# Making every second selection matrix of an edge sum on the vector engine

## The chip, the cores and the metric

The kernel runs on one core of a Trainium2 chip. The metric is the device time of one execution in microseconds (us), as the median of several runs. The core's engines are named as in the profile: PE (TensorE, matrix products; PEld is its loading of the stationary operand), DVE (VectorE), ACT (ScalarE), POOL (GpSimd) and SP (SyncE, here a pure controller of transfers).

## The reference

One fused layer over 3125 nodes of 256 features and 50,000 edges:

```
gnn: support = segment_sum(w[:, None] * x[src], dst, 3125)
     h = relu(concat([x, support]) @ W + b)
mix: channel projection, batch norm, relu, a linear-attention mixture
     over q, k, v, divided by a row sum, projected back
out: residual, LayerNorm, then the top 2 of 8 experts (256 -> 1024 -> 256)
```

The edges come sorted by destination. The part that the change touches is `segment_sum`, the weighted sum of gathered rows by destination node.

## The kernel before

The nodes are cut into 25 tiles of T = 125. Since support is multiplied by W afterwards, the kernel first writes x times that part of W to `y_d` in device memory; its rows are what is gathered. The edge list is cut into 397 blocks of 128 edges. POOL fetches each by an indirect transfer (L560) into a ring of 16 blocks, two of which make a superblock. SP frees superblocks (L455) and announces those that have landed (L458).

A block is summed by destination with a matrix product: a *selection matrix* of 128 edges x 125 nodes, holding the edge's weight at its node and zero elsewhere, times the block of 128 x 256. The work is cut into 223 *units*, each of two such products into one of two PSUM buffers (L705, on PE). DVE adds the unit's sum to the accumulator of its tile (L1343). PE may begin unit u once the add of unit u-2 is done (`g_acc`).

A selection matrix is made in two steps. DVE compares the destination rows of eight blocks with the numbers 0 to 124 and writes eight one-hot matrices in bf16 with one operation (`hots`, L1317, 56 of them). ACT copies one of the eight, scaled by the edge weights, into one of eight f32 buffers `sel` (`select`, L939, 446 of them). ACT works three units (`AH` = 6 blocks) ahead of PE. `rowb` holds the rows in bf16, `wcols` the weights in f32, `iota` the numbers.

The units are interleaved by hand with other work; in every engine's program the order is fixed. Units 0 to 41 run beside 42 steps of the channel projection (L716 on PE, L945 on ACT, L1352 on DVE); then follows the batch norm, whose six wide Relu (L958) have selects between them; then 28 segments of the mixture with some 5.6 units each, among whose operations is a reciprocal of 125 x 512 (L1392 on DVE); then 16 units beside the residual and the LayerNorm. Units take the time from about 150 to 770 us. Behind them come the routing and the experts (L838, L848).

## Time and profile before

| what | us |
|---|---|
| median of 3 runs | 1251.29 |
| lowest and highest run | 1248.43, 1261.54 |
| the profiled execution | 1260.24 |
| its span, first to last instruction | 1258.4 |
| PE, DVE, ACT, POOL busy in it | 1012.5, 681.3, 598.2, 628.4 |

The profile shows one execution, which is 9 us longer than the median. Its times are read against its own 1260.24 us. "Busy" leaves out what an engine issues or waits for; idle time of an engine is put down to the event that ended it, by the semaphores. "Remote" is an event whose sender the profile does not see. A group like x892 counts trace records: a product of f32 has two of them.

### The profile page before, as it was taken

How to read it: one execution, taken by the hardware profiler on the slowest of the kernel's cores; microseconds unless marked ns; L12 is line 12 of the kernel's file. 1: busy time of each engine (PE TensorE's matmuls, PEld its weight loads, DVE VectorE, ACT ScalarE, POOL GpSimd, SP SyncE). 2: the span in 40 equal slices, each digit the busy share in tenths (PEclk: the TensorE clock that was granted, in tenths of full speed). 3: DMA queues.
4: the chain of work that ended last, by engine and by line, in shares of the span. 5: the costliest groups of instructions: out<-in, count | busy, mean ns of one | idle time of the engine just before them, and what ended most of it. 6: DMA issues, size and time to landing. Idle time of an engine off the chain costs nothing.

```text
span 1258.4 us, 21882 instructions
## 1 busy us (share of the span) xinstructions
PE 1012.5 (80%) x5493; PEld 823.1 (65%) x5494; DVE 681.3 (54%) x1493; ACT 598.2 (48%) x1559; POOL 628.4 (50%) x601
## 2 busy tenths in 40 slices
PE   3889688975677777677777648569999999999995
PEld 1456344554565666565665426468999999999995
DVE  8999834442555565565466259653444444444441
ACT  0535244549666676667566453223343343333331
POOL 2473376665665666666666654013433433433431
PEclk8889789997887788888897866579999999999998
DMA  7112222332222223222232354862222222222221
GB/s 157 34 31 85 59 88 88 91 90 85 88 87 85 84 86 93 84 89 87 86 92 83 93 174 187 282 203 56 35 42 34 35 42 34 34 42 34 35 41 18
DMA packets 53870, 103.07 MB, mean 82 GB/s; under 512 B 14924, under 2 KB 36241, under 8 KB 51613
## 3 DMA queue, kind: packets, MB, share of 16 engines
q0 software_dynamic: 30448, 67.69, 21.5%
q1 hardware_dynamic: 22408, 30.48, 7.8%
q10 hardware_dynamic: 932, 3.95, 0.9%
q8 instruction: 34, 0.56, 0.2%
q14 instruction: 48, 0.39, 0.1%
HBM read 83.96 MB, written 18.13 MB: 81 GB/s over the span
## 4 chain that ended last, share of the span: by engine, by line
PE 54%; DVE 13%; another core or an unknown queue 12%; issue 8%; ACT 7%; DMA 2%; SPq 1%; DVEq 1%; POOL 0%; ACTq 0%; POOLq 0%
PE ps L838 16%; PE ps L848 15%; PE ps L705 10%; PE ps L716 3%; ACT arena_e L939 3%; PE ps L753 3%; DVE arena_a L1262 2%; DVE arena_a L1256 2%; DVE arena_c L1343 1%; PE ps L784 1%; PE ps L828 1%; DMA x<-in_x 1%; PE ps L795 1%; PE ps L731 1%
## 5 line engine op out<-in xcount | busy, mean ns | idle before, releaser
L560 POOL DMA_INDIRECT arena_c<-y_d,arena_e x397 | 392.8, 990 | 213.9 <-SPq L455 104.5
L705 PE MATMUL ps<-arena_c,arena_e 128*125 x892 | 282.0, 453 | 154.6 <-ACT arena_e L939 56.4
L705 PEld LDWEIGHTS ps<-arena_c,arena_e 128*125 128x125 f32 x892 | 185.4, 223 | 232.9 <-issue 207.4
L939 ACT ACTIVATE arena_e<-arena_e 128x125 f32<-128x125 bf16 x446 | 202.2, 509 | 109.0 <-remote 53.1
L1343 DVE TENSOR_TENSOR arena_c<-arena_c,ps 125x256 f32 x223 | 92.8, 416 | 261.3 <-remote 127.5
L592 POOL DMA_INDIRECT out<-node,bn x56 | 100.9, 1801 | 248.9 <-DVE node L1626 224.5
L1065 ACT ACTIVATE arena_d<-ps,small 128x128 f32<-128x128 f32 x448 | 121.5, 382 | 181.2 <-PE ps L838 146.3
L848 PE MATMUL ps<-arena_c,arena_d 128*128 x896 | 204.2, 381 | 0.4 <-ACT arena_d L1065 0.4
L848 PEld LDWEIGHTS ps<-arena_c,arena_d 128*128 128x128 f32 x896 | 167.1, 191 | 21.4 <-issue 0.6
L838 PEld LDWEIGHTS ps<-node,arena_d 128*128 128x128 f32 x896 | 106.0, 194 | 2.6 <-DVE node L1618 1.2
L838 PE MATMUL ps<-node,arena_d 128*128 128x128 f32 x896 | 106.3, 278 | 0.8 <-DVE node L1618 0.8
L838 PEld LDWEIGHTS ps<-node,arena_e 128*128 128x128 f32 x896 | 104.4, 192 | 2.5 <-DVE node L1618 1.1
L838 PE MATMUL ps<-node,arena_e 128*128 128x128 f32 x896 | 104.7, 275 | 0.8 <-DVE node L1618 0.8
L1392 DVE RECIPROCAL arena_c<-arena_c 125x512 f32<-125x512 f32 x25 | 83.7, 3347 | 3.2 <-issue 3.2
L1631 DVE TENSOR_SCALAR arena_e<-arena_e 128x256 f32<-128x256 f32 x56 | 23.1, 413 | 108.2 <-DMA arena_e<-z_d,bn 108.2
L716 PE MATMUL ps<-arena_c,arena_d 128*128 128x500 f32 (+1 forms) x168 | 73.8, 563 | 6.0 <-DVEq L1311 6.0
L581 POOL DMA_INDIRECT arena_e<-z_d,bn x56 | 55.9, 999 | 25.5 <-issue 13.4
L1076 ACT ACTIVATE node<-ps,bn 128x256 f32<-128x256 f32 x56 | 26.5, 473 | 86.4 <-PE ps L848 86.4
L753 PE MATMUL ps<-arena_d 128*125 128x256 f32 x200 | 64.2, 479 | 0.0
L1626 DVE SCALAR_TENSOR_TENSOR node<-arena_a,bn,node 128x256 f32<-128x256 f32 x56 | 27.2, 485 | 64.1 <-ACT node L1076 63.3
L753 PEld LDWEIGHTS ps<-arena_d 128*125 128x125 f32 x200 | 49.8, 249 | 11.5
L1618 DVE TENSOR_SCALAR node<-ps,small 128x128 f32<-128x128 f32 x112 | 40.8, 406 | 28.2 <-PE ps L828 27.0
(344 smaller groups left out, 1349.3 us busy)
## 6 DMA issues: line engine op xcount, KB each, us to landing
arena_a<-in_W SPq DMA_DIRECT2D x8, 1024.0 KB, 12.3
arena_c<-y_d,arena_e POOLq DMA_INDIRECT x397
arena_c<-in_W SPq DMA_DIRECT2D x5, 1024.0 KB
arena_c<-in_W ACTq DMA_DIRECT2D x3, 1024.0 KB
x<-in_x SPq DMA_DIRECT2D x5, 560.0 KB
z_d<-x SPq DMA_DIRECT2D x5, 560.0 KB
out<-x SPq DMA_DIRECT2D x5, 560.0 KB
y_d<-arena_c SPq DMA_DIRECT2D x15, 125.0 KB
```

The costliest lines, as they stand in the source:

```text
L560: pool.indirect_dma_start(ring[:, b % GR, :], None, io["y_d"], bass.IndirectOffsetOnAxis(gix[:, at:at + 1], 0)).then_inc(gth[b % GR], 16)
L581: pool.indirect_dma_start(xsb[b % 4], None, io["z_d"], bass.IndirectOffsetOnAxis(fetch[:, b:b + 1], 0)).then_inc(xs_in[b % 4], 16)
L592: pool.indirect_dma_start(io["out"], bass.IndirectOffsetOnAxis(home[:, b:b + 1], 0), ysb[b % 2], None, compute_op=ALU.add, oob_is_err=True ...
L705: mm = nc.tensor.matmul(unit_sums(u), sel[(2 * u + j) % SR], ring[:, ds(at + j, 1), :].rearrange("p a c -> p (a c)"), start=(j == 0), stop ...
L716: mm = nc.tensor.matmul(ps[:, j, 0:w], wq[:, k, 128 * j:128 * j + 128], HT[:, k, i * TC:i * TC + w], start=(k == 0), stop=(k == 1))
L753: mm = nc.tensor.matmul(ps[0:T, 5, 0:C], oT[t % 2][:, k, :], wres[:, k, :], start=(k == 0), stop=(k == 3))
L838: mm = nc.tensor.matmul(psf[:, 1024 * s + 128 * j:1024 * s + 128 * j + 128], W1b[s][:, k, 128 * j:128 * j + 128], xeT[s][:, k, :], start=( ...
L848: mm = nc.tensor.matmul(out, gel[s][:, 128 * k:128 * k + 128], W2[:, ds(e, 1), k, :], start=(k == 0), stop=(k == 7))
L939: nc.scalar.activation(sel[b % SR], hot[b // 8 % 2][:, :, b % 8], ACT.Copy, scale=wcols[:, b:b + 1]).then_inc(selm, 1)
L1065: ins = nc.scalar.activation(gel[s % 2][:, 128 * j:128 * j + 128], psf[:, 1024 * (s % 2) + 128 * j:1024 * (s % 2) + 128 * j + 128], ACT.Ge ...
L1343: V.tensor_tensor(part, part, unit_sums(u), ALU.add).then_inc(g_acc, 1)
L1392: V.reciprocal(rden, den[t % 2]).then_inc(v_at, 1)
```

## The change

ACT makes the selection matrix of the first block of each unit only, 223 of them. The one-hots are made for these blocks alone, eight units at a time: 28 operations `hots` in place of 56, each reading every second element of `rowb`. The matrix of the second block is made by DVE in one operation, `select_odd`: `iota` compared with the edge's row, times the edge's weight, both as columns with one value for each partition. The rows come from a new tile `row_odd` in f32, filled by one operation at the start. The first three `select_odd` stand at the start, ahead of a bias operation, and each later one right behind an add: add u, then select_odd u+3. PE waits for both makers.

```diff
+        row_odd = ED[:, 2108:2108 + UP]
...
-                pe.wait_ge(selm, 2 * u + 2)
+                pe.wait_ge(selm, u + 1)
+                pe.wait_ge(sel_odd, u + 1)
...
             def select(b):
-                if b >= EN:
+                u = b // 2
+                if b >= EN or b % 2:
                     return
-                act.wait_ge(hot_ready, b // 8 + 1)
-                need(act, g_mm, (b - SR) // 2 + 1)
-                nc.scalar.activation(sel[b % SR], hot[b // 8 % 2][:, :, b % 8], ACT.Copy, scale=wcols[:, b:b + 1]).then_inc(selm, 1)
+                act.wait_ge(hot_ready, u // 8 + 1)
+                need(act, g_mm, u - SR // 2 + 1)
+                nc.scalar.activation(sel[b % SR], hot[u // 8 % 2][:, :, u % 8], ACT.Copy, scale=wcols[:, b:b + 1]).then_inc(selm, 1)
...
+            V.tensor_tensor(row_odd, both[1][:, 1, :], ubase, ALU.subtract)
...
             def hots(n):
-                if 8 * n >= EN:
+                if 8 * n >= EU:
                     return
-                need(v, selm, min(8 * (n - 1), EN))
-                V.tensor_tensor(hot[n % 2], rowb[:, 8 * n:8 * n + 8].unsqueeze(1).to_broadcast([128, T, 8]), iota_g,
+                need(v, selm, min(8 * (n - 1), EU))
+                even = rowb[:, 16 * n:16 * n + 16].rearrange("p (u j) -> p j u", j=2)[:, 0, :]
+                V.tensor_tensor(hot[n % 2], even.unsqueeze(1).to_broadcast([128, T, 8]), iota_g,
                                 ALU.is_equal).then_inc(hot_ready, 1)
             hots(0)
             hots(1)
+
+            def select_odd(u):
+                if u >= EU:
+                    return
+                need(v, g_mm, u - SR // 2 + 1)
+                V.tensor_scalar(sel[(2 * u + 1) % SR], iota[:, 0:T], row_odd[:, u:u + 1], wcols[:, 2 * u + 1:2 * u + 2],
+                                ALU.is_equal, ALU.mult).then_inc(sel_odd, 1)
+            for u in range(3):
+                select_odd(u)
             bias(HB, NT)
...
                 V.tensor_tensor(part, part, unit_sums(u), ALU.add).then_inc(g_acc, 1)
                 digits(u + 1)
-                if u % 4 == 1:
-                    hots(u // 4 + 2)
+                select_odd(u + 3)
+                if u % 8 == 5:
+                    hots(u // 8 + 2)
```

ACT's program at the batch norm, before: a wide Relu (L958), then three selects (L939), and so on to the mixture's first operation (L967).

```order
L958 ACTIVATE arena_a<-arena_a,bn 128x3125 [waits bn_ready]
L939 ACTIVATE arena_e<-arena_e 128x125 [waits g_mm,selection_hot] x3
L958 ACTIVATE arena_a<-arena_a,bn 128x3125
L939 ACTIVATE arena_e<-arena_e 128x125 [waits g_mm,selection_hot] x3
L958 ACTIVATE arena_a<-arena_a,bn 128x3125
```

The same place now, with the Relu at L961 and the selects at L942:

```order
L961 ACTIVATE arena_a<-arena_a,bn 128x3125 [waits bn_ready]
L942 ACTIVATE arena_e<-arena_e 128x125 [waits g_mm,selection_hot] x2
L961 ACTIVATE arena_a<-arena_a,bn 128x3125
L942 ACTIVATE arena_e<-arena_e 128x125 [waits g_mm,selection_hot]
L961 ACTIVATE arena_a<-arena_a,bn 128x3125
```

Where three selects stood between two Relu, two and one stand in turn: 2, 1, 2, 1 and 2 in the five gaps.

DVE's program in one segment of the mixture, before: adds (L1343) with the operations of the mixture and one `hots` (L1317) between them. L1340 and L1330 are address work ahead of an add.

```order
L1343 TENSOR_TENSOR arena_c<-arena_c,ps 125x256 [waits g_acc,g_mm]
L1317 TENSOR_TENSOR arena_e<-arena_e,arena_d 128x1000 [waits selection_ready]
L1380 TENSOR_SCALAR small<-small 125x1 [waits mix_root]
L1388 TENSOR_REDUCE arena_c<-arena_c 125x16 [waits mix_attention,mix_s_out]
L1340 ISA
L1343 TENSOR_TENSOR arena_c<-arena_c,ps 125x256 [waits g_acc,g_mm]
L1392 RECIPROCAL arena_c<-arena_c 125x512 [waits mix_den]
L1340 ISA
L1343 TENSOR_TENSOR arena_c<-arena_c,ps 125x256 [waits g_acc,g_mm]
```

The same segment now, where the add is L1357, the reciprocal L1407 and `select_odd` L1331:

```order
L1357 TENSOR_TENSOR arena_c<-arena_c,ps 125x256 [waits g_acc,g_mm]
L1331 TENSOR_SCALAR arena_e<-small,arena_e 128x125 [waits g_mm]
L1322 TENSOR_TENSOR arena_e<-arena_e,arena_d 128x1000 [waits selection_ready]
L1395 TENSOR_SCALAR small<-small 125x1 [waits mix_root]
L1403 TENSOR_REDUCE arena_c<-arena_c 125x16 [waits mix_attention,mix_s_out]
L1354 ISA
L1357 TENSOR_TENSOR arena_c<-arena_c,ps 125x256 [waits g_acc,g_mm]
L1331 TENSOR_SCALAR arena_e<-small,arena_e 128x125 [waits g_mm]
L1407 RECIPROCAL arena_c<-arena_c 125x512 [waits mix_den]
L1354 ISA
L1357 TENSOR_TENSOR arena_c<-arena_c,ps 125x256 [waits g_acc,g_mm]
```

A `select_odd` follows each add, ahead of whatever came next on DVE; `hots` stands at every eighth add in place of every fourth. POOL's and SP's programs are the same in both kernels.

## Rows read from the trace of the kernel before

**Rows 1.** The page's costliest groups: busy us, mean ns, idle before, releaser.

```profile
L560 POOL DMA_INDIRECT arena_c<-y_d,arena_e x397 | 392.8, 990 | 213.9 <-SPq L455 104.5
...
L939 ACT ACTIVATE arena_e<-arena_e 128x125 f32<-128x125 bf16 x446 | 202.2, 509 | 109.0 <-remote 53.1
L1343 DVE TENSOR_TENSOR arena_c<-arena_c,ps 125x256 f32 x223 | 92.8, 416 | 261.3 <-remote 127.5
...
L1392 DVE RECIPROCAL arena_c<-arena_c 125x512 f32<-125x512 f32 x25 | 83.7, 3347 | 3.2 <-issue 3.2
```

**Rows 2.** The page's chain of waits that ended last, by engine.

```profile
PE 54%; DVE 13%; another core or an unknown queue 12%; issue 8%; ACT 7%; DMA 2%; SPq 1%; DVEq 1%; POOL 0%; ACTq 0%; POOLq 0%
```

**Rows 3.** Busy us of each engine by stretch (x records), granted PE clock, DMA.

```profile
290.00:325.00 35.00, 20.30 (x89) 15.45 (x88) 10.69 (x18) 29.64 (x46) 21.72 (x23) 0.84 0.31 92
325.00:690.00 365.00, 273.76 (x1230) 221.51 (x1230) 214.17 (x314) 243.41 (x577) 238.09 (x239) 0.83 0.29 87
690.00:770.00 80.00, 47.64 (x137) 31.90 (x138) 39.28 (x101) 38.14 (x114) 39.10 (x40) 0.72 0.33 108
```

**Rows 4.** Waits from 320 to 850 us: total us, times, longest.

```profile
ACT arena_e L939 <- remote: 53.1, 16, 7.6
PE ps L705 <- ACT arena_e L939: 50.8, 19, 7.4
...
PE ps L705 <- DVE arena_c L1343: 32.5, 16, 4.3
```

**Rows 5.** Time line in the mixture: start, us, engine, idle before and its end.

```profile
427.76 1.90 PE L705 MATMUL ps<-arena_c,arena_e 128*125 x8
...
433.48 0.95 DVE L1343 TENSOR_TENSOR arena_c<-arena_c,ps 125x256 f32 x2 [1.33 <-remote]
433.54 0.92 ACT L939 ACTIVATE arena_e<-arena_e 128x125 f32<-128x125 bf16 x2 [4.91 <-remote]
...
434.16 2.06 PE L705 MATMUL ps<-arena_c,arena_e 128*125 x4 [4.08 <-ACT arena_e L939]
...
440.72 0.42 DVE L1343 TENSOR_TENSOR arena_c<-arena_c,ps 125x256 f32 x1 [3.43 <-PE ps L705]
```

**Rows 6.** Time line at the batch norm, of ACT and PE.

```profile
286.24 1.31 ACT L939 ACTIVATE arena_e<-arena_e 128x125 f32<-128x125 bf16 x3
...
306.73 1.72 ACT L939 ACTIVATE arena_e<-arena_e 128x125 f32<-128x125 bf16 x4
306.88 1.43 PE L731 MATMUL ps<-small,arena_a 128*125 128x128 f32 x5 [3.86 <-ACT arena_a L958]
```

**Rows 7.** The add L1343: idle of DVE before it, and who waited for it.

```profile
L1343 DVE TENSOR_TENSOR arena_c<-arena_c,ps x223: 360/421/424, 161.6 to 770.9; 125x256 f32 x112
...
  remote: 127.5, 40
  PE ps L705: 97.2, 55
...
  PE ps L705: 41.1, 20
```

**Rows 8.** Durations of single lines (ns min/median/max), and two pieces of time line.

```profile
L1317 DVE TENSOR_TENSOR arena_e<-arena_e,arena_d x56: 662/672/702, 155.2 to 754.6; 128x1000 bf16<-128x1000 bf16 x56
L1221 DVE TENSOR_SCALAR arena_a<-arena_a x1: 347/347/347, 73.8 to 73.8; 25x228 bf16<-25x228 f32 x1
L1222 DVE TENSOR_SCALAR arena_a<-arena_a x1: 414/414/414, 74.0 to 74.0; 25x228 bf16<-25x228 f32 x1
L1283 DVE TENSOR_TENSOR arena_c<-arena_c,small x2: 3358/3488/3618, 144.4 to 156.4; 125x3072 f32<-125x3072 f32 x1, 125x3328 f32<-125x3328 f32 x1
157.64 3.23 POOL L560 DMA_INDIRECT arena_c<-y_d,arena_e  x1 [0.30 <-issue]
201.53 1.37 DVE L1361 TENSOR_SCALAR arena_d<-arena_d,bn 128x128 f32<-128x128 f32 x6
202.25 0.95 POOL L560 DMA_INDIRECT arena_c<-y_d,arena_e  x1 [0.30 <-issue]
```

More of the change, by code:

```diff
@@ L380, in build @@
         gth = [sem(f"gathered{k}") for k in range(GR)]
-        hot_ready, selm, g_mm, g_acc = sem("selection_hot"), sem("selection_ready"), sem("g_mm"), sem("g_acc")
+        hot_ready, selm, sel_odd, g_mm, g_acc = sem("selection_hot"), sem("selection_ready"), sem("selection_odd"), sem("g_mm"), sem("g_acc")
         n_x, n_v, n_p = sem("node_rows"), sem("node_stats"), sem("node_rows_of_pool")
```

## The prediction

> **What bounds the kernel now.** I read the chain of waits first, then the busy time by stretch, then the waits of the stretch in which the edge work runs beside the mixture, and last the time line of one place in it. The chain [rows 2] gives the vector engine (DVE) 13% of the span and ScalarE (ACT) 7%; 54% is TensorE (PE), most of it in the experts, which the change does not touch. What it touches lies between 150 and 770 us. There no engine is full [rows 3]: from 325 to 690 us PE is busy for 274 of 365 us, ACT 243, DVE 214, GpSimd (POOL) 238. So it is a chain of short waits that sets the pace, and the question is which of them ends last.
>
> By the list of waits [rows 4] PE stands before L705 for 50.8 us "for ACT L939", the very operation that is halved, and for 32.5 us for the add L1343. Read alone, that promises a lot. The time line of one such place takes most of it back [rows 5]. PE's records end at 427.76 + 1.90 = 429.66 us. Then DVE starts its next add at 433.48 after 1.33 us of waiting for something the trace calls remote, ACT its next select at 433.54 after 4.91 us for the same, and PE goes on at 434.16. All three were held by one event. The select of 433.54 is not the one PE needs: the program makes selections three units ahead, and this one is for a later unit. What PE took up at 434.16 is the end of the first of the two adds: x2 in 0.95 us at a mean of 0.416 [rows 1] means that the first ended near 433.90, 0.26 us before PE started. The label on PE's wait is that of the last writer of the tile, not of the event. So I count the selections as early in the mixture stage, and the adds, on DVE, as what PE is waiting for there.
>
> One stretch is different. Between 290 and 325 us ACT is busy for 29.6 of 35 us [rows 3], with six wide Relu and three selects between each two of them, without a gap [rows 6]; PE then waits 3.86 us for the last Relu.
>
> **The change, part by part.** *Price of the new operation.* The trace has no operation of DVE with two pointer scalars at this shape. The nearest is L1361, 128 x 128 f32 with one pointer scalar: six in 1.37 us, 0.23 each [rows 8]. What a second scalar costs is bounded by L1221 and L1222, equal shapes with 347 and 414 ns: +0.07. I take 0.30 us, ends 0.23 and 0.41 (L1222 itself). 223 of them are 67 us of DVE, 51 to 91.
>
> *Price of the one-hots.* L1317 goes from 56 to 28 operations of equal size. At 0.672 us [rows 8] that is 28 x 0.672 = 18.8 us saved. It now reads every second element, and the longest plain addition of f32, L1283, takes 3.618 us for 3328 elements, 1.09 ns each [rows 8]; 1000 elements at that pace are 1.09 us, and the saving shrinks to 37.6 - 28 x 1.09 = 7 us. I take the lower saving (7 us), as nothing in the trace shows such a stride: net DVE work +60 us, ends +32 (51 less 18.8) and +84. The operation runs many units ahead of its reader, so either price is hidden.
>
> *ACT.* 223 selects go. Back to back one is worth 1.72 - 1.31 = 0.41 us [rows 6] (mean of one 0.509, overlapped [rows 1]), so 91 us of ACT's queue go. What of it lies on the path: between the six Relu stand five groups of three selects, of which the order rows leave 2, 1, 2, 1 and 2, so seven of fifteen go. ACT is last there: 7 x 0.41 = **-2.9 us**. In the mixture ACT's queue becomes shorter by 2.8 selects a segment, but ACT's own waits there are for the same late event [rows 4, 5] (53.1 us under that name), so I count nothing; ends 0 and, if PE's waits for L939 are what they are called, -25 (rival A).
>
> *DVE.* Each select_odd stands right behind an add and so ahead of the next one. PE's new wait (selection_odd) can't end last by this order: selection u is ahead of add u-2 in DVE's queue, and unit u has always waited for that add. What the change does is make adds later. Of the 223 adds, 40 were preceded by idle time of DVE that ended with the remote event and 55 by idle time that ended with PE [rows 7]; for these 95 the 0.30 us falls into idle time (127.5 + 97.2 us). The other 128 stand in a row of work (some of them after short issue gaps) and shift by 0.30 us, if nothing ahead gives way. PE waited for an add 20 times [rows 7]. The rows don't pair the two, so I take the share: 20 x 128/223 x 0.30 = **+3.4 us**. Ends: 0, and 128 x 0.30 = +38 if every shifted add shifts PE.
>
> *Start.* row_odd adds one operation of 228 elements ahead of the first selects, **+0.4 us** by L1222, which has as many to a partition [rows 8]. The first three select_odd (0.9 us) push the second bias operation, whose start is 156.4 and whose end 160.0 us [rows 8]; the first add is at 161.6 [rows 7], so 1.6 us cover them. If the cover were gone, +0.9.
>
> *Tail, 690 to 770 us.* Sixteen units: DVE gets 16 x 0.30 = 4.8 us and ACT loses 16 x 0.41 = 6.6 us, both at half load [rows 3]. I count 0, ends -6.6 and +4.8.
>
> *POOL and SP.* Their orders do not change. While L1361 ran, POOL's gather issue took its usual 0.95 us [rows 8] against a mean of 0.990 [rows 1], so I count 0; the other end is rival C.
>
> **Sum.** 0.4 - 2.9 + 3.4 = +0.9 us against the profiled execution's 1260.24 us, that is 1261.1. That execution lies 9 us above the median of the three runs, 1251.29; the forecast for the median is 1251.29 + 0.9, about **1252 us**. Alone, with its near ends (0 to +8 for the adds, -6.6 to +4.8 for the tail), it spans 1241 to 1264. One per cent, 12.5 us, is about what a measurement of this kernel tells from no change: 1239 to 1264.
>
> **Rivals.** *A, the selections were the last after all.* For it: 50.8 us of PE's waits under their name [rows 4], and 53.1 us that ACT stands before L939, after which it has two selects to make. Against it: the time line [rows 5], with PE's next start 0.26 us after an add. If half of the 50.8 us goes with half of the selections, -25.4: 1252 - 25 = **1227 us**. Chance 0.26.
>
> *B, DVE becomes the bound, slower.* One place: the add in the mixture segments, whose chain is PE's unit, add, select_odd, next add, PE two units on. With two PSUM buffers PE can be only two units ahead of the adds. It decides where adds stand behind each other without idle time, from the point where the 0.30 us of each no longer ends in the next idle stretch, such as 3.43 us at 440.72 [rows 5]. For it: 128 adds in rows of work, and each segment's reciprocal of 3.35 us on the same queue [rows 1]. Against it: DVE at 214 of 365 us [rows 3]. With half of the 128 adds passed on to PE, 64 x 0.30 = +19: 1252 + 19 - 3 (that term of the sum is then in it) = **1268 us**; 1287 if all are. Chance 0.19.
>
> *C, the new operations hold POOL.* If each delays a gather issue by its own length, POOL's 397 issues get 223 x 0.30 = 67 us more. They wait 104.5 us for freed ring space [rows 1], so much of it is swallowed; a third outside gives +22: **1274 us**. For it: beside the second bias operation (156.4 to 160.0 us) one gather issue took 3.23 us from 157.64 on [rows 8]. Against it: beside the six L1361, the nearest kin of the new operation, the issue took 0.95. Chance 0.07.
>
> The Trainium skill, "SBUF — State Buffer", section on the two separate sides, has this as a rule: some modes of the vector engine share a pair of ports with GpSimd as an exclusive lock, so a transfer issued from GpSimd waits for its descriptors. Where the new operation falls under it, the sum would be C's, 1274, and by the row of L1361 it is 1252; the trace agrees with the rule beside the bias operation alone.
>
> *D, the halves do not take effect*, because PE still waits for the later of two engines: by the order rows both selections are made three units ahead, so the time would be the old one, 1251. Chance 0.02.
>
> **Numbers.** The forecast has 0.46, A 0.26, B 0.19, C 0.07, D 0.02. Faster by over 1% is A, 0.26; within 1% the forecast and D, 0.48; slower by over 1% B and C, 0.26. For 8 in 10 the range must take in the forecast, half of A and most of B and C: **1227 to 1275 us**. The forecast alone has 1241 to 1264.
>
> **What the changed profile will show.** Right: ACT's select group at 223 and about 105 us busy; the new operation near 0.30 us mean; gather issues still 0.99; PE's wait "for ACT L939" of about the same length, now under another name; the Relu stretch 3 us shorter. Wrong by A: PE's idle time ahead of L705 falls by over 20 us. By B: PE's waits for the add rise by over 15 us, with DVE busy ahead of it. By C: the mean of the gather issue rises to 1.1 us and more. The prediction fails, too, if the late event between PE and its readers has a cause that either half of the change moves, as I could not find its source in the trace.

## The result and the profile after

The changed kernel takes 1245.01 us in the median of 42 runs, the kernel before 1250.76 us in 42 runs beside it. The ratio is 0.9952 with a 95% interval of 0.9933 to 0.997, so the change makes the kernel 6 us (0.5%) faster. On another chip, beside the experiments below, it was 0.9927 (0.9906 to 0.9948). The forecast was +0.9 us with "within 1%" as likeliest. The time lies in the stated range, which was wide enough to hold half of rival A, but the change has the other sign, and the interval excludes no change: the prediction was wrong. In both kernels the runs fall into two groups some 9.6 us apart (29 and 13 of the runs before, 26 and 16 of the changed kernel), and in either group the changed kernel is 6.5 us faster in the mean.

The page of the changed kernel, its costliest groups (busy us, mean ns, idle before and releaser), answers to [rows 1]:

```profile
L561 POOL DMA_INDIRECT arena_c<-y_d,arena_e x397 | 402.9, 1015 | 205.4 <-issue 102.7
L707 PE MATMUL ps<-arena_c,arena_e 128*125 x892 | 274.5, 442 | 153.5 <-SPq L459 49.8
...
L1357 DVE TENSOR_TENSOR arena_c<-arena_c,ps 125x256 f32 x223 | 92.4, 414 | 203.8 <-remote 109.9
...
L942 ACT ACTIVATE arena_e<-arena_e 128x125 f32<-128x125 bf16 x223 | 112.1, 512 | 141.7 <-PE ps L707 71.7
...
L1331 DVE TENSOR_SCALAR arena_e<-small,arena_e 128x125 f32<-128x125 f32 x223 | 77.5, 348 | 29.9 <-issue 27.9
```

The new operation takes 0.348 us in the mean, where 0.30 was taken from L1361 and L1222 together; records in a row overlap, and the first three take 0.86 us, 0.26 from start to start. ACT's selections fell by 90 us, from 202.2 to 112.1, and this execution is only 4.6 us shorter than that of the kernel before: for most of them nothing waited. DVE as a whole is busy for 736.4 us in place of 681.3, 55 us more, and its idle time before the adds fell from 261.3 to 203.8 us, by 58 us: in this execution the new work went into idle time. POOL's gather issue rose from 0.990 to 1.015 us.

PE's idle time ahead of its products for the units stayed as it was, 154.6 and 153.5 us, though the wait that came first in it has another name now. The kernel before:

```profile
L705 PE MATMUL ps<-arena_c,arena_e 128*125 x892 | 282.0, 453 | 154.6 <-ACT arena_e L939 56.4
```

The engines' busy time by stretch, in the columns of [rows 3]:

```profile
290.00:325.00 35.00, 22.84 (x92) 17.65 (x92) 14.92 (x31) 26.81 (x33) 23.36 (x24) 0.77 0.29 85
325.00:690.00 365.00, 267.83 (x1222) 218.84 (x1223) 244.26 (x429) 188.90 (x442) 244.84 (x241) 0.85 0.29 88
690.00:770.00 80.00, 52.49 (x169) 34.07 (x168) 50.68 (x137) 28.48 (x90) 42.53 (x43) 0.80 0.35 114
```

In the mixture DVE went up by 30 us and ACT down by 54 us, and PE did about as much in 365 us as before. The waits of the same stretch (320 to 850 us: total us, times, longest) answer to [rows 4]:

```profile
DVE arena_c L1357 <- remote: 73.9, 27, 6.1
...
ACT arena_e L942 <- remote: 43.1, 15, 4.9
...
PE ps L707 <- DVE arena_c L1357: 36.4, 22, 4.3
...
PE ps L707 <- ACT arena_e L942: 19.7, 8, 6.0
...
PE ps L707 <- DVE arena_e L1331: 14.7, 8, 4.9
```

PE's waits under the name of ACT's selections fell from 50.8 to 19.7 us. Of these 31 us, 14.7 appeared under the name of the new operation, some 10 as waits for landed gathers (32.8 to 42.4 us), and 4 as waits for the add. In these two executions the stretch between the Relu and the row norms is nevertheless equally long, by the start of the last wide Relu and of the first square of the row norms (start of the first and of the last instruction of a line, after "ns min/median/max"):

```profile
L958 ACT ACTIVATE arena_a<-arena_a,bn x6: 2977/2978/2992, 283.3 to 303.8; 128x3125 f32<-128x3125 f32 x6
L1033 ACT ACTIVATE node<-arena_a x25: 400/403/421, 733.9 to 753.3; 125x256 f32<-125x256 f32 x25
L1462 DVE SCALAR_TENSOR_TENSOR x<-arena_a,small,x x25: 475/478/485, 756.4 to 767.9; 125x256 f32<-125x256 f32 x25
```

and of the changed kernel:

```profile
L961 ACT ACTIVATE arena_a<-arena_a,bn x6: 2977/2977/2993, 286.9 to 304.6; 128x3125 f32<-128x3125 f32 x6
L1036 ACT ACTIVATE node<-arena_a x25: 400/403/422, 734.9 to 747.9; 125x256 f32<-125x256 f32 x25
L1477 DVE SCALAR_TENSOR_TENSOR x<-arena_a,small,x x25: 474/477/486, 751.0 to 764.0; 125x256 f32<-125x256 f32 x25
```

From the last Relu to the first square it is 733.9 - 303.8 = 430.1 us before and 734.9 - 304.6 = 430.3 us after. The Relu stretch went from 20.5 to 17.7 us, the row-norm loop from 19.4 to 13.0, the closing loop of DVE from 11.5 to 13.0. One execution of each does not tell how much of this is chance, above all in the mixture and the row-norm loop. So the section on the stages of all runs puts these stretches of every run side by side.

In the row-norm loop of the kernel before, ACT does not work without a gap. Four of its squares start 0.6 to 1.8 us late:

```profile
741.07 0.42 ACT L1033 ACTIVATE node<-arena_a 125x256 f32<-125x256 f32 x1 [1.80 <-issue]
...
742.52 0.42 ACT L1033 ACTIVATE node<-arena_a 125x256 f32<-125x256 f32 x1 [0.93 <-ACT node L1033]
...
744.59 0.42 ACT L1033 ACTIVATE node<-arena_a 125x256 f32<-125x256 f32 x1 [0.74 <-remote]
...
748.54 0.42 ACT L1033 ACTIVATE node<-arena_a 125x256 f32<-125x256 f32 x1 [0.61 <-ACT node L1033]
```

These gaps make up 4.1 of its 19.4 us. In the changed execution the loop has no such gap, so the 6.4 us between the two loops are not all due to its six fewer selections.

### The profile page after: what moved, and what is told of

It is laid out like the page before. It is cut to its first block, busy times and chain, and to the rows that moved or that the text cites. A ratio compares the mean times of both kernels' runs of the same rounds, so it can differ in the third digit from the quotient of the medians.

```text
span 1253.9 us, 21857 instructions
## 1 busy us (share of the span) xinstructions
PE 1005.9 (80%) x5493; PEld 818.8 (65%) x5494; DVE 736.4 (59%) x1689; ACT 509.3 (41%) x1336; POOL 636.9 (51%) x601
## 4 chain that ended last, share of the span: by engine, by line
PE 57%; DVE 18%; another core or an unknown queue 10%; issue 7%; ACT 3%; DMA 3%; SPq 1%; DVEq 1%; POOL 0%; ACTq 0%; POOLq 0%
PE ps L840 16%; PE ps L850 15%; PE ps L707 12%; PE ps L718 3%; PE ps L755 3%; DVE arena_c L1407 3%; DVE arena_a L1265 2%; DVE arena_c L1357 2%; DVE arena_a L1259 2%; PE ps L786 1%; DMA x<-in_x 1%; PE ps L830 1%; PE ps L733 1%; ACT arena_e L942 1%
## 5 line engine op out<-in xcount | busy, mean ns | idle before, releaser
L561 POOL DMA_INDIRECT arena_c<-y_d,arena_e x397 | 402.9, 1015 | 205.4 <-issue 102.7
L707 PE MATMUL ps<-arena_c,arena_e 128*125 x892 | 274.5, 442 | 153.5 <-SPq L459 49.8
L707 PEld LDWEIGHTS ps<-arena_c,arena_e 128*125 128x125 f32 x892 | 178.0, 215 | 231.2 <-issue 208.4
L1357 DVE TENSOR_TENSOR arena_c<-arena_c,ps 125x256 f32 x223 | 92.4, 414 | 203.8 <-remote 109.9
L942 ACT ACTIVATE arena_e<-arena_e 128x125 f32<-128x125 bf16 x223 | 112.1, 512 | 141.7 <-PE ps L707 71.7
L1331 DVE TENSOR_SCALAR arena_e<-small,arena_e 128x125 f32<-128x125 f32 x223 | 77.5, 348 | 29.9 <-issue 27.9
L1407 DVE RECIPROCAL arena_c<-arena_c 125x512 f32<-125x512 f32 x25 | 83.6, 3345 | 0.0
```

Of the source, the lines that this page charges most:

```text
L561: pool.indirect_dma_start(ring[:, b % GR, :], None, io["y_d"], bass.IndirectOffsetOnAxis(gix[:, at:at + 1], 0)).then_inc(gth[b % GR], 16)
L707: mm = nc.tensor.matmul(unit_sums(u), sel[(2 * u + j) % SR], ring[:, ds(at + j, 1), :].rearrange("p a c -> p (a c)"), start=(j == 0), stop ...
L942: nc.scalar.activation(sel[b % SR], hot[u // 8 % 2][:, :, u % 8], ACT.Copy, scale=wcols[:, b:b + 1]).then_inc(selm, 1)
L1331: V.tensor_scalar(sel[(2 * u + 1) % SR], iota[:, 0:T], row_odd[:, u:u + 1], wcols[:, 2 * u + 1:2 * u + 2], ALU.is_equal, ALU.mult).then_in ...
L1357: V.tensor_tensor(part, part, unit_sums(u), ALU.add).then_inc(g_acc, 1)
L1407: V.reciprocal(rden, den[t % 2]).then_inc(v_at, 1)
```

## Experiments: the change stage by stage

Each result below is the ratio to the kernel before, run beside it on the same chip, with its 95% interval in brackets; most are from 10 to 12 runs. In the four of this section, a table of units says whose odd matrix DVE makes; the others are made by ACT as before, and the one-hots are those of the kernel before. The edit:

```diff
+def on_dve(u):
+    return u >= 210              # s_bn: 45 <= u <= 53; s_mix: 54 <= u <= 209; s_proj: u < 45
...
-                if b >= EN or b % 2:
+                if b >= EN or b % 2 and on_dve(u):
                     return
...
-                if u >= EU:
+                if u >= EU or not on_dve(u):
                     return
```

The tail alone:

> The change in the tail alone: only units 210 to 222 (their selections stand from the first row-norm loop of ACT on) have the odd matrix made by DVE; all others as before, and the one-hots as before. Theory 1 (the gain came where ACT's selections stand in an unbroken row of ACT work that others wait for): the row-norm loop of 25 squares, 733.9 to 753.8 us before, gets 6 x 0.41 = 2.5 us shorter by the selects alone and up to 6.4 us as in the changed trace; DVE's closing loop gets 1.5 us longer; together -1 to -5 us, ratio 0.996 to 0.999. Theory 2 (the tail's 4.7 us in the two profiles were chance of gather arrivals): 0, ratio 1.000.

Measured: 1.0007 (0.9971 to 1.0042). The closing loop is 13.0 us, as in the changed kernel; the row-norm loop is 17.4 us, 2 us below that of the kernel before. The two nearly cancel, so a good part of the 4.9 us that the tail gained between the first two profiles (19.4 + 11.5 against 13.0 + 13.0) did not come from the tail's own selections.

The batch norm alone:

> The change at the batch norm alone: units 45 to 53. Theory 1: the stretch from the first to the last wide Relu goes from 23.5 to 20.2 us (8 of the 18 selects there gone, 0.41 each, 7 of them between the Relu: 15 less 7), the whole -2.9 us, ratio 0.9977. Rival: the Relu stretch gets shorter but the mixture after it waits for gathers or adds all the same, ratio 1.000.

Measured: 1.0 (0.9967 to 1.0034). The Relu stretch fell to 17.6 us, as in the changed kernel. The whole time can't confirm a gain of that size or deny it.

The mixture alone:

> The change in the mixture segments alone: units 54 to 209. Theory 1: no gain there, 0 to +4 us (ratio 1.000 to 1.003), as in the two profiles (411.2 and 411.1 us from the first reciprocal to add 206). Rival A in a small form (the selections are last in some of the segments): -3 to -6 us, ratio 0.995 to 0.998.

Measured: 0.9975 (0.9947 to 1.0003), 430.5 us of mixture. It is not slower, as it should have been by the prediction's term for the adds: 156 of the 223 units have 2.4 of its 3.4 us, and the interval ends at +0.4 us. A small gain can't be told from none here.

The projection alone:

> The change in the projection stage alone: units 0 to 44, with the three select_odd and row_odd at the start. In the two profiles the first Relu came 3.6 us later in the changed kernel. Theory 1: that was chance of gather arrivals in one execution, the start costs 0.4 us: ratio 1.000 to 1.001. Rival: the added DVE work delays the statistics and the batch norm by 2 to 4 us: ratio 1.002 to 1.003.

Measured: 0.9985 (0.9956 to 1.0013). The first Relu starts at 288.0 us; in the runs that leave the projection as before it starts at 283 to 289 us. So the 3.6 us by which it was late in the changed profile lie within the spread of one kernel's executions.

These four had an uncertainty as large as the effects, and they left the mixture open.

## Experiments: one engine's half at a time

ACT's relief without DVE's work:

```diff
-                if u >= EU:
+                if u >= SR // 2:
                     return
                 need(v, g_mm, u - SR // 2 + 1)
                 V.tensor_scalar(sel[(2 * u + 1) % SR], ...
...
-                pe.wait_ge(sel_odd, u + 1)
+                pe.wait_ge(sel_odd, min(u + 1, SR // 2))
```

> ACT's relief without DVE's price: DVE makes the odd matrices of units 0 to 3 alone, and all later units use those again (so their sums leave out the right odd block). ACT makes 223 selections as in the change. Theory 1 (ACT stands last at the Relu stretch and in the row-norm loop; DVE's price is small and lies in the closing loop and some adds): -2.9 at the batch norm, -3 to -6 in the row-norm loop, 0 in the closing loop, -1 to -3 in the mixture: -7 to -11 us, ratio 0.991 to 0.995, some 2 us better than the change. Rival B' (DVE's price is what ate a large gain in the mixture): -15 us or more, ratio under 0.988.

Measured: 0.9967 (0.9938 to 0.9996), -4 us. It is not better than the change. The Relu stretch is 17.6 us, and the mixture 435.1. Rival B' falls: with gathers there is no large gain of ACT's that DVE eats. Theory 1's own number, -7 to -11 us, is missed too.

DVE's work without ACT's relief:

```diff
-                if b >= EN or b % 2:
+                if b >= EN:
                     return
...
-                nc.scalar.activation(sel[b % SR], ...
+                if b % 2:
+                    need(act, selm, 2 * u - 2)
+                nc.scalar.activation(unread[u % 2] if b % 2 else sel[b % SR], ...
```

> DVE's price without ACT's relief: DVE makes all odd matrices, and ACT still makes 446, the odd ones into two buffers that nobody reads. Theory 1: Relu stretch 23.5 us again, row-norm loop 18 to 20 us again, closing loop 13.5 us, some adds 0.35 us later: +1.5 to +5 us, ratio 1.001 to 1.004. Rival B': the adds of the mixture are pushed, +8 us or more, ratio 1.006 and up. If the one-hots (28 in place of 56) are worth something, it shows here as a smaller loss.

Measured: 0.9973 (0.9939 to 1.0007). No loss shows, though DVE has all its new work; the interval leaves room for 1 us at the most. The closing loop is 13.0 us, the Relu stretch 21.1, and the mixture 437.2, the longest of the runs with no second dose, so that a loss of 1 or 2 us there isn't excluded. The row-norm loop is 14.6 us: ACT has all its selections in it, as before, and works without a gap.

The one-hots as before:

```diff
-                even = rowb[:, 16 * n:16 * n + 16].rearrange("p (u j) -> p j u", j=2)[:, 0, :]
-                V.tensor_tensor(hot[n % 2], even.unsqueeze(1)...
+                V.tensor_tensor(hot[n % 2], rowb[:, 8 * n:8 * n + 8].unsqueeze(1)...
...
-                if u % 8 == 5:
-                    hots(u // 8 + 2)
+                if u % 4 == 1:
+                    hots(u // 4 + 2)
```

> The change with the one-hots as before: 56 operations over eight blocks each, of which ACT uses the even columns. Theory 1: the one-hots are off the path: -5 us, ratio 0.9955, as the change. Rival: with 28 at 1.19 us (33 us) against 56 at 0.67 (38 us) and fewer places in the row-norm loop they are part of the gain: -2 us or less, ratio 0.998 and above.

Measured: 0.9959 (0.9923 to 0.9995), as the change. No effect of the one-hots shows. In the changed kernel one takes 1.193 us, where the bound from L1283 was 1.09, so 28 of them save 4 us of DVE and not 7:

```profile
L1322 DVE TENSOR_TENSOR arena_e<-arena_e,arena_d x28: 1184/1193/1201, 155.6 to 727.9; 128x1000 bf16<-128x1000 bf16 x28
```

The Trainium skill, "VectorE: DVE Perf Modes", section on mode 2x_1P, asks for 16-bit operands with a step of one; the trace agrees, 0.672 us with a step of one and 1.193 us with a step of two.

The change without its closing loop:

```diff
 def on_dve(u):
+    return u < 217
```

> The change up to unit 216: units 217 to 222, whose odd matrices DVE makes in its closing loop, are made by ACT, with the one-hots as before. Theory 1: the closing loop is 12.0 us as before in place of 13.5: 1 to 1.5 us better than the run with the one-hots as before, ratio 0.994. Rival: ACT's two more selections for each of the last units are late after its table load, no gain, ratio as that run.

Measured: 0.9921 (0.9883 to 0.9959), 1241.89 us against 1252.83 beside it, with a closing loop of 11.5 us. It is 4.8 us better than the run before it, which is more than the 1.5 us of the loop; the rest is within the uncertainty of the two.

## Experiments: ACT's order, and no gathers

The changed kernel again:

> The changed kernel itself again, beside the next three. All theories: ratio 0.993 to 0.997; its profile gives a second sample of the mixture (from the last wide Relu to add 206, 424 us in the first, 424 to 430 us in five kernels that leave the mixture as before or change only one of its two engines) and of the row-norm loop (13.5 us in the first, 16.9 to 19.9 in kernels with ACT's old selections there).

Measured: 0.9927 (0.9906 to 0.9948); mixture 431.0, row-norm loop 15.1 us.

The kernel before with the mixture's steps ahead of ACT's selections:

```diff
+                if s < NT:
+                    rows_out(s)
                 for b in range(2 * cut4[0], 2 * cut4[1]):
                     select(b + AH)
                 if s < NT:
-                    rows_out(s)
+                    sums_out(s)
...
```

> The kernel before, with ACT's program alone written in another order: in each quarter of a mixture segment the mixture's own step comes ahead of the selections of that quarter. As many selections as before, all on ACT. Theory M (in the mixture ACT's selections stand ahead of mixture steps that PE or DVE need next, so halving them shortens that path): -3 to -6 us, ratio 0.995 to 0.998, as the change's own mixture. Rival (the selections' place in ACT's queue is no matter, what gained was something else): ratio 0.999 to 1.001; or a loss if PE now waits for selections.

Measured: 1.0017 (0.9996 to 1.0038), mixture 436.4 us. Theory M falls: it is not that mixture steps stood behind selections. PE's waits under the name of ACT's selections are 14.8 us over the whole run here, against 56.4 in the kernel before, with as many selections and no gain.

No gathers after the first 16, in both kernels:

```diff
+                if b >= GR:
+                    pool.sem_inc(given, 1)
+                    continue
                 pool.indirect_dma_start(ring[:, b % GR, :], None, io["y_d"], ...
...
-                    sp.wait_ge(gth[b % GR], 16 * (b // GR + 1))
+                    sp.wait_ge(given, b - GR + 1)   # for b >= GR
```

> The kernel before with gathers left out: only the first 16 blocks are fetched, later blocks are announced without a transfer, so the sums are not those of the edges. Theory L (the late events, at which PE's results reach all other engines 4 us late some 50 times between 330 and 735 us, belong to the gathers in flight): they are gone, the mixture falls from 424 to 428 us to under 350 us. Rival: they stay, the mixture loses under 30 us.

> The change with gathers left out in the same way. Against the run before this one it shows what the change does to the mixture when gathers are not in the way. If ACT's relief matters by itself: 5 us or more faster than that run in the mixture; if DVE's price does: slower by 3 to 30 us; the Relu stretch 20.7 against 23.5 us, the closing loop 13.5 against 12.0 us in either case.

Measured: 1079.85 us (0.8581, 0.8553 to 0.8608) for the kernel before without gathers and 1105.2 us (0.8798, 0.8751 to 0.8844) for the change without gathers, from four runs each. **Without gathers the change costs some 20 us**: the two profiled executions are 1078.04 and 1097.57 us, 19.5 apart. The medians are 25 us apart, but the four runs of the change spread over 14.5 us, and its profiled one is the shortest. The two profiles, first that of the kernel before, by the same lines as above:

```profile
L965 ACT ACTIVATE arena_a<-arena_a,bn x6: 2974/2976/2993, 261.2 to 281.7; 128x3125 f32<-128x3125 f32 x6
L1040 ACT ACTIVATE node<-arena_a x25: 401/403/422, 565.9 to 580.5; 125x256 f32<-125x256 f32 x25
```

```profile
L968 ACT ACTIVATE arena_a<-arena_a,bn x6: 2975/2978/2993, 261.6 to 279.3; 128x3125 f32<-128x3125 f32 x6
L1043 ACT ACTIVATE node<-arena_a x25: 401/403/422, 587.3 to 600.3; 125x256 f32<-125x256 f32 x25
```

The mixture is 565.9 - 281.7 = 284.2 us without the change and 587.3 - 279.3 = 308.0 us with it: +23.8 us. The Relu stretch still gains 2.8 us and the row-norm loop 1.6 (14.6 to 13.0). PE's waits for the add (total, times, longest), without the change and with it:

```profile
PE ps L712 <- DVE arena_c L1350: 21.9, 22, 2.8
```

```profile
PE ps L714 <- DVE arena_c L1364: 38.1, 33, 2.4
```

They rise by 16 us, over the 15 that the prediction named as the sign of rival B, and 9.4 us of waits for the new operation come on top. So rival B's mechanism is real, and so is its price. What hides it in the real kernel is seen in the two groups of adds, of the kernel before and of the change, both without gathers (the last columns are the idle time before them):

```profile
L1350 DVE TENSOR_TENSOR arena_c<-arena_c,ps 125x256 f32 x223 | 91.9, 412 | 95.9 <-PE ps L712 84.7 <-remote 4.7 <-issue 4.0
```

```profile
L1364 DVE TENSOR_TENSOR arena_c<-arena_c,ps 125x256 f32 x223 | 91.5, 410 | 66.1 <-PE ps L714 60.5 <-remote 4.5 <-DVE x L1484 0.3
```

The late events, 127.5 us ahead of the adds before [rows 1], are 4.7 us without gathers. Theory L holds: without gathers the late events are gone. With gathers the mixture is 430 us long, without them 284, and new work of DVE falls into the difference. The run takes away two things at once, though: PE's waits for landed gathers go too, from 36.2 to 1.6 us in the kernel before. So it shows that the gathers hide the price, and not that the late events alone do.

## Experiments: doses, and the number of gathers in flight

Every select_odd twice:

```diff
                                 ALU.is_equal, ALU.mult).then_inc(sel_odd, 1)
+                need(v, again, u - 1)
+                V.tensor_scalar(unread[u % 2], iota[:, 0:T], row_odd[:, u:u + 1], ...).then_inc(again, 1)
```

> The change with every select_odd done twice, the second time into two buffers that nobody reads: 67 to 78 us more on DVE, 50 of them in the mixture. Theory S (with gathers in flight the mixture is paced by the gather stream and by the late events, and DVE's work falls into those waits): 0 to +5 us in the mixture, +2.0 in the closing loop, +2 to +7 in all against the changed kernel (ratio to the kernel before 0.997 to 1.001). Rival P (DVE's price is paid and another gain covered it): the mixture 20 us longer, as without gathers, ratio 1.010 and up.

Measured: 1.0027 (1.0 to 1.0054), mixture 441.5 us, closing loop 14.5 us. The second dose lengthens the mixture by about 11 us (441.5 against 430.3 and 431.0). That is more than theory S gave and half of rival P: a part of the second dose shows, where no price of the first did.

Half as many selections again on ACT, in the kernel before:

```diff
+                if b % 2 == 0:
+                    need(act, again, b // 2 - 1)
+                    nc.scalar.activation(unread[b // 2 % 2], hot[b // 8 % 2][:, :, b % 8], ...).then_inc(again, 1)
                 nc.scalar.activation(sel[b % SR], hot[b // 8 % 2][:, :, b % 8], ...).then_inc(selm, 1)
```

> The kernel before with half as many selections again on ACT (each even one also into a buffer that nobody reads): 91 us more on ACT, 64 of them in the mixture. Theory S: the mixture 0 to +5 us, the Relu stretch +3.3, the row-norm loop +2.5 to +5: +6 to +13 us, ratio 1.005 to 1.010. Theory M2 (ACT's selections are on the mixture's path, and the change gained by halving them): the mixture 10 us or more longer, ratio 1.013 and up.

Measured: 1.0044 (1.0017 to 1.0071), +5.5 us by the ratio; the Relu stretch is 23.7 us (+3.2), the mixture 435.2. The only profile of the kernel before has 430.1, but four others with its mixture (s_tail, s_bn, s_proj, bn_loop) have 434.7 to 436.7, and 435.2 lies among them: no price of 64 us more on ACT shows in the mixture. This is the dose test of rival A, and A falls by it.

Six superblocks ahead in place of eight, in the kernel before:

```diff
-                    need(pool, freed, b // 2 - RS + 1)
+                    need(pool, freed, b // 2 - 6 + 1)
```

> The kernel before with POOL allowed six superblocks of the ring ahead in place of eight, so that at most four gathers are in flight. Theory G (a late event ends when the gathers in flight have landed, so fewer in flight end it earlier): the mixture 10 us or more shorter, ratio under 0.992. Rival: the number in flight is no matter for the late events, and POOL stands longer before freed superblocks: ratio 1.005 and up.

Measured: 0.9894 (0.9868 to 0.9921), 11 us faster by the medians, but not by theory G: the adds still wait 133.8 us for late events, and the mixture is 430.9 us, some 4 us below the mean of the nine profiles without the change in the table below, and not 10. The first Relu starts at 279.6 us, 4 to 10 us earlier than in the runs that leave the projection as before, and the row-norm loop is 16.1 us. Why the ring's limit helps in these places isn't settled.

The ring's limit with best1, and one step further:

> The run best1 (the change up to unit 216, one-hots as before) together with six superblocks ahead in place of eight. If the two gains lie in different stretches (the projection stage by the ring, the Relu stretch and the row-norm loop by the change), they add: 0.9921 and 0.9894 give about 0.982, -22 us. If both come out of the same late events: 0.988 to 0.990.

Measured: 0.9873 (0.9834 to 0.9912), the fastest ratio of all that fetch every block, 1244.09 us beside 1259.74 of the kernel before. The gains of 0.9921 and 0.9894 add only in part, if at all: the interval leaves out the 0.982 of a full sum. The mixture is 430.4 us, as with the ring's limit alone.

> The same with five superblocks ahead, so that a superblock is freed only after the one before has landed, two gathers in flight at the most. If fewer in flight is better throughout: better than the run before it. Theory S (the gather stream paces the mixture): POOL now stands before every pair of gathers, the stages with units get slower by 10 us or more.

Measured: 1.2634 (1.2589 to 1.2679). Its waits (total, times, longest):

```profile
POOL arena_c L575 <- SPq L470: 506.3, 194, 6.5
...
PE ps L722 <- SPq L473: 373.8, 160, 6.6
```

POOL waits for freed superblocks 194 times, 2.6 us in the mean, and PE for landed gathers 160 times, 2.3 us in the mean. There is no wait of the adds for late events left in this run.

The change where ACT stands last, and nowhere else:

```diff
 def on_dve(u):
+    return 45 <= u <= 53 or 210 <= u <= 216
```

> DVE makes the odd matrices of units 45 to 53 and 210 to 216 alone, those whose selections stand between the Relu and in the row-norm loop; the mixture and the projection as before, eight superblocks. If the gain of the change lies only where ACT stands last: -2.8 - 2 to -4 in the row-norm loop, ratio 0.994 to 0.996, not worse than the change. If the mixture gives its own 3 to 5 us: 0.996 to 0.998, and worse than best1 (0.9921) by that.

Measured: 0.9962 (0.9941 to 0.9983), -4.8 us; Relu 17.7, mixture 436.7, row-norm loop 17.3, closing loop 11.5 us. Moving 16 of the 223 matrices gives the larger part of what the change gives. best1, which moves 217, is at 0.9921, some 5 us better, though their intervals overlap.

## The stages of all runs

Worked out from the starts of the same three lines in each run's profile, as shown above (us; the mixture is from the start of the last Relu to that of the first square):

| run | Relu | mixture | row norms | closing |
|---|---|---|---|---|
| before | 20.5 | 430.1 | 19.4 | 11.5 |
| s_bn | 17.6 | 435.2 | 18.6 | 11.5 |
| s_proj | 20.5 | 436.3 | 19.0 | 11.5 |
| s_tail | 20.5 | 434.7 | 17.4 | 13.0 |
| steps_first | 20.5 | 436.4 | 20.5 | 11.5 |
| act_more | 23.7 | 435.2 | 20.1 | 11.5 |
| bn_loop | 17.7 | 436.7 | 17.3 | 11.5 |
| a_only | 17.6 | 435.1 | 17.2 | 11.5 |
| d_only | 21.1 | 437.2 | 14.6 | 13.0 |
| changed kernel | 17.7 | 430.3 | 13.0 | 13.0 |
| r_after | 17.7 | 431.0 | 15.1 | 13.1 |
| s_mix | 20.5 | 430.5 | 16.4 | 11.5 |
| hots_all | 17.7 | 428.9 | 15.9 | 13.0 |
| best1 | 17.7 | 427.5 | 16.0 | 11.5 |
| dve_twice | 17.6 | 441.5 | 15.5 | 14.5 |
| ring6 | 20.5 | 430.9 | 16.1 | 11.5 |
| best_ring6 | 17.7 | 430.4 | 13.6 | 14.7 |

The Relu stretch and the closing loop repeat to 0.1 us for the same program, but for the closing loop of best_ring6, 14.7 us where the units' order gives 11.5; its cause is open. In the mixture, the profile of the kernel before, from which the prediction was made, is the shortest of the nine with the whole ring that lack the change on either engine or on both there; the other eight are 434.7 to 437.2. The five with the change on both engines are 427.5 to 431.0, mean 429.6. So with gathers the mixture became some 5 us shorter, by the mean of the nine (435.2), and neither half alone shows it. Why it takes both is open.

The row-norm loop depends on more than its own selections. Without a gap it takes 14.6 us with twelve selections (d_only, and the kernel before without gathers) and 13.0 with six, 1.6 us less; all above that is gaps. With the whole ring it took 18.6 to 20.5 us in the five runs with ACT's selections all through, 17.2 to 17.4 where DVE or nobody makes the odd ones in the loop but the mixture lacks DVE's work (s_tail, bn_loop, a_only), and 13.0 to 16.4 wherever DVE makes them in the mixture, s_mix and d_only among them, whose loops have all twelve. Why the gaps are shorter there is open.

## Why the prediction was wrong, step by step

- **What bounds it.** Right in part: the wait that the page puts down to ACT's selections is not one for them. It fell by 31 us while PE's whole idle time ahead of the units stayed at 154 us, half as many selections again showed no price in the mixture (act_more), and another order of ACT's queue took the name away and gave nothing (steps_first). Rival A fell with it. That the adds on DVE are what PE waits for instead holds without gathers; with them it does not set the pace.
- **The Relu stretch, -2.9 us.** Right: -2.8, in every run that has the change there.
- **The adds, +3.4 us, and ACT's relief in the mixture, 0.** This step failed. The row "PE waited for an add 20 times" was multiplied by the share of adds without idle time and by 0.30, and nothing was set against it. The mixture should have become 2.4 us longer by it; by the profiles' means it became 5 us shorter, and s_mix alone excludes more than +0.4 us. The price exists: without gathers the mixture is 23.8 us longer, which is more than rival B's 19 and less than the 38 of the term's other end. With gathers it isn't paid. In the eight runs with the whole ring and no new work of DVE in the mixture the waits for late events ahead of the adds are 127.5 to 161.1 us, 146 in the mean; in the six that have it once they are 109.9 to 132.8, 118 in the mean, and 96.3 with the second dose. So DVE waits 27 us less for late events and 16 us less for PE (90 to 74 us). That DVE's waits shrink when it has more to do is shown; that the work is free there because a late event lets PE and DVE start at the same instant is the likely reason, and argued. Where the 5 us of gain come from is open: neither ACT's relief (435.1) nor DVE's work (437.2) alone shows them.
- **The tail, 0 us.** This step failed too, by size. The row-norm loop is ACT's, and there 1.6 us go by six fewer selections where it has no gaps, and 2 us or more with them. The closing loop is DVE's, and there 6 new operations cost 1.5 us. The prediction read both as half loaded from a window of 80 us that held both.
- **The start, +0.4 us.** The first add comes 2.2 us later in that execution (163.8 against 161.6 us), more than was forecast, but no effect on the first Relu can be told from the spread: of the seven runs with the whole ring and DVE's new work in the projection, six have it at 283.8 to 288.0 us and d_only at 277.4.
- **POOL, 0 us, and rival C.** Right in the main. The gather issue went from 0.990 to 1.015 us: 397 x 0.025 = 10 us of POOL's time and not 67, and POOL's wait for freed superblocks is shorter by as much (104.5 to 94.7 us). The Trainium skill, "SBUF — State Buffer", section on the two separate sides, has the exclusive lock as a rule; for this operation the trace shows no hold of its length: between 320 and 760 us, issues that overlap a select_odd took 1.03 us in the mean and the others 1.01, and in r_after 1.00 and 1.03. Beside the second bias operation (125 x 3328, 3.6 us) one issue is held in both kernels: it ends 0.8 us behind that operation, at 160.87 against 160.05 us before and at 163.00 against 162.18 us after.
- **Rival B** had the mechanism and the place right, but its condition is not met while gathers keep DVE idle. It comes true as soon as they don't.
- **The signs.** As forecast: 223 selections of ACT (112 us busy, 105 forecast), the new operation near 0.30 us (0.348), the Relu stretch 3 us shorter. Not as forecast: PE's wait for ACT's selections did not stay as long under another name, as 34 of 51 us are left under the two makers' names. The signs of A (PE's idle time down by over 20 us), of B (waits for the add up by over 15, measured 32.5 to 36.4) and of C (issues of 1.1 us) did not come.
- **A sum.** The span "1241 to 1264" of the forecast alone does not come out of the ends named for it: 0 to +8 for the adds and -6.6 to +4.8 for the tail give 1242 to 1262. Nothing else rests on it.

The sum by the profiles: -2.8 (Relu), -2 to -3 (row norms), +1.5 (closing loop), -5 (mixture) is -8 to -9 us; the whole showed 6 us on one chip and 9 on another. The mixture's and the row norms' terms are means of single executions of different kernels, and rougher than the other two.

## What to carry to other kernels

Where several engines start again at the same instant after a wait with an unknown sender, do not price work by the name on the wait: in this mixture half of ACT's selections could be taken away alone, or DVE's work added alone, and neither showed a change. Look for stretches in which one engine works in an unbroken row and another stands behind it, as at the Relu here, and count those first. Read such rows loop by loop: a window that holds an ACT-bound and a DVE-bound loop shows both engines half loaded. Before a price is spread over a stage, ask what would hide it, and take that away in an experiment: the same change was worth -6 us with the gathers and some +20 us without.

## What the hardware showed that was not expected

By the profile's records, PE's results reach the other engines late at times while gathers issued by POOL are in flight. In [rows 5] the records of two units end at 429.66 us, and DVE, ACT and PE go on at 433.5 to 434.2; without gathers the wait of the adds for such events falls from 127.5 to 4.7 us, and the kernel is 180 us faster. Whether the products themselves end late or only the word of them is not known, as the ends of PE's records are modelled. With four gathers in flight at the most these waits are as long as before (133.8 us), with two they are gone.

A stretch between the tail and the experts is 61 us long in some executions and 52 us in others, whatever the kernel. The granted clock of PE there tells them apart, of the kernel before in the first 20 us of that stretch:

```profile
771.40:791.40 20.00, 19.90 (x110) 19.38 (x111) 17.21 (x60) 6.81 (x18) 13.10 (x16) 0.57 0.98 396
```

and of the run s_tail:

```profile
777.80:797.80 20.00, 18.12 (x154) 16.34 (x154) 18.66 (x67) 11.40 (x29) 13.11 (x16) 0.98 0.98 394
```

At 0.98 (2.4 GHz nearly throughout) PE handles 154 records in the time in which it handles 110 at 0.57 (1.2 GHz for most of it). In the 10 us ahead of this stretch PE was busy for 7.55 us at a granted clock of 0.86 in the first and for 6.57 us at 0.91 in the second, which does not tell the two apart. These 9 us are more than the change is worth. They are the likely reason for a part of the 17 us by which runs of the kernel before lie apart, but only profiled executions show the stretch, so this is not shown for the others. Small ratios here need many runs.
